# Fused rows in other engine orders with TensorE's part unrolled, and tables and first loads of a stage issued earlier

**Trace summary.** How to read it: one execution, slowest core, us unless ns; L and a number is a source line. 1 busy time by engine, 2 the same in 40 slices (tenths; PEclk the granted TensorE clock), 3 DMA queues, 4 the chain that set the end, 5 groups by cost and what they waited for, 6 DMA issues and landing times.

```text
span 2947.3 us, 68736 instructions
## 1 busy us (share of the span) xinstructions
PE 2735.2 (93%) x23808; PEld 2327.5 (79%) x23808; DVE 2028.5 (69%) x3898; ACT 1711.5 (58%) x4309; POOL 1416.4 (48%) x1338
## 2 busy tenths in 40 slices
PE   6998888994999999998799998899999999699998
PEld 5887777883788888887588887688888888588887
DVE  4665555654888888886565554788888888466664
ACT  3555445552777777776344442677777777344443
POOL 7666666665866666664200001866666666000000
PEclk9999999997999999999899999999999999799999
DMA  1000000012111111111211111111111111122221
GB/s 25 30 29 28 28 28 28 31 50 65 42 38 37 37 37 39 40 39 40 73 55 54 53 52 40 44 38 39 40 38 37 37 37 32 54 82 80 76 76 44
DMA packets 149258, 130.57 MB, mean 44 GB/s; under 512 B 23133, under 2 KB 147327, under 8 KB 149100
## 3 DMA queue, kind: packets, MB, share of 16 engines
q1 hardware_dynamic: 146796, 119.87, 13.5%
q0 software_dynamic: 2304, 8.47, 1.0%
HBM read 77.54 MB, written 50.33 MB: 43 GB/s over the span
## 4 chain that ended last, share of the span: by engine, by line
PE 67%; issue 4%; DMA 2%; POOL 1%; DVE 1%; ACT 1%; SPq 0%; DVEq 0%; POOLq 0%; ACTq 0%
PE const_banks L1202 6%; PE const_banks L1204 6%; PE const_banks L1203 6%; PE const_banks L1315 5%; PE const_banks L1317 5%; PE const_banks L1316 5%; PE const_banks L1284 5%; PE const_banks L1294 4%; PE const_banks L1269 4%; PE const_banks L1257 4%; PE const_banks L1329 2%; PE const_banks L1331 2%; PE const_banks L1330 2%; PE const_banks L1279 2%; PE const_banks L1246 2%
## 5 line engine op out<-in xcount | busy, mean ns | idle before, releaser
L873 POOL TENSOR_TENSOR attn_qk<-attn_rot_a,attn_rot_b 128x1024 f32<-128x1024 f32 x128 | 365.0, 2851 | 470.4 <-PE const_banks L1257 364.5
L937 ACT ACTIVATE attn_E<-const_banks,attn_nbias,attn_rn 128x128 f32<-128x128 f32 x1024 | 456.3, 471 | 3.9 <-DVE attn_nbias L1111 3.7
L879 POOL TENSOR_TENSOR attn_rn<-attn_ssm,const_neg_half 128x16 f32<-128x16 f32 x128 | 373.6, 2919 | 16.5 <-DVE attn_ssm L1101 5.5
L860 POOL TENSOR_TENSOR ffn_rstd<-ffn_var,const_neg_half 128x4 f32<-128x4 f32 x32 | 32.3, 1010 | 725.8 <-DVE ffn_var L1036 725.8
L1202 PE MATMUL const_banks<-weights_w_hi,attn_xT_hi 128*128 128x512 f32 x768 | 314.9, 410 | 4.7 <-DVE attn_rot_b L1082 4.1
L1315 PE MATMUL const_banks<-ffn_xT_hi,ffn_w_hi 128*128 128x512 f32 x704 | 283.6, 403 | 25.2 <-DVE ffn_gated L1135 21.6
L1204 PE MATMUL const_banks<-weights_w_hi,attn_xT_lo 128*128 128x512 f32 x768 | 303.1, 395 | 0.0
L1203 PE MATMUL const_banks<-weights_w_lo,attn_xT_hi 128*128 128x512 f32 x768 | 301.0, 392 | 0.0
L1135 DVE SCALAR_TENSOR_TENSOR ffn_gated<-const_banks,ffn_b_col,ffn_gate 128x512 f32<-128x512 f32 (+1 forms) x192 | 143.7, 748 | 225.1 <-ACT ffn_gate L1004 217.7
L1317 PE MATMUL const_banks<-ffn_xT_hi,ffn_w_lo 128*128 128x512 f32 x704 | 279.9, 398 | 0.0
L1316 PE MATMUL const_banks<-ffn_xT_lo,ffn_w_hi 128*128 128x512 f32 x704 | 279.8, 397 | 0.0
(11 more groups left out here) (171 smaller groups left out, 7945.9 us busy)
## 6 DMA issues: line engine op xcount, KB each, us to landing
attn_x_<-xa SPq DMA_DIRECT2D x128, 128.0 KB, 2.1
attn_x_res<-xa SPq DMA_DIRECT2D x128, 128.0 KB, 2.1
xb<-attn_x_new SPq DMA_DIRECT2D x128, 128.0 KB, 1.7
ffn_x_<-xb SPq DMA_DIRECT2D x32, 512.0 KB
h<-ident_h SPq DMA_DIRECT2D x64, 128.0 KB, 1.7
xa<-ident_n SPq DMA_DIRECT2D x64, 128.0 KB, 1.7
xa<-ffn_x_new SPq DMA_DIRECT2D x16, 512.0 KB, 3.6
ffn_add<-h SPq DMA_DIRECT2D x16, 512.0 KB, 7.0
```

The source lines that it names most:

```text
L873: pool.tensor_tensor(qk[:, slot].rearrange("p a n -> p (a n)"), rot_a[:].rearrange("p a h d -> p (a h d)"), rot_b[:].rearrange("p a h d -> ...
L879: pool.tensor_tensor(rn[:, slot], ssm[:], c["neg_half"][:], ALU.pow).then_inc(s["rn_done"], 1)
L937: last = act.activation(E[:, r, i], ps_s[:, r, i * P:(i + 1) * P], ACT.Exp, bias=nbias[:, r, i:i + 1], scale=rn[:, slot, h:h + 1], accum_o ...
```

**Old kernel.**

| | before |
|---|---|
| median of 3 runs | 2950.63 us (2949.73 to 2951.7) |
| the profiled execution | 2949.1 us, span 2947.3 us |
| mean granted TensorE clock | 0.974 |
| TensorE busy (matmul) | 2735.2 us, 93% of the span |
| VectorE, ScalarE, GpSimd busy | 69%, 58%, 48% |
| TensorE's share of the chain that ended last | 67%, and 4% issue |

**Computes.**

```python
# tokenizer: 128 patches of 16 samples per row, each with a mask of ones
xm = concat([x.reshape(64, 128, 16), ones], -1)              # 32 wide
h = silu(xm @ W_h + b_h) @ W_o + b_o + xm @ W_r + b_r        # hidden width 1024
# attention without weights, 16 heads of 16
n = layernorm(h); nc = n - mean over tokens
h = h + softmax(nc @ nc.T per head) @ n
# two layers on layernorm(h)
x = layernorm(h)
for l in range(2):
    s = shift_token(x)                                       # upper half from the token before
    q, k, v = split(s @ wqkv[l])                             # 8 heads of 64
    q, k = rotary_xpos(l2norm(q) * q_scale[l], l2norm(k) * k_scale[l])
    x = x + local_attention(q, k, v) @ wo[l]                 # window 128, causal
    s = layernorm(shift_token(x)) * ln_g[l] + ln_b[l]
    a, g = split(s @ w1[l] + b1[l])                          # 682 each
    x = x + (a * gelu(g)) @ w2[l] + b2[l]
return h + x
```

**Patch.**

- In the fused rows TensorE's steps are all written out (`loop=False`); the other engines keep the loop. The orders within a step are new on TensorE, VectorE, ScalarE and GpSimd. The turned maxima go to bank 4 (`ps_turn`) instead of bank 5, the turned tokens to bank 6 (`ps_hid`). ScalarE's copy of `h` is done one step later, its copy of `outT` one step earlier, at the end of the step.
- At the start the tokenizer's weights are loaded ahead of the tokens, four copies build `w_stack` instead of five, and waits stand just ahead of their first use.
- The tables and column constants (`Tables`) are loaded at step 8 of the fused rows, not at the start of the second block.
- Groups 0 and 1 of each feed-forward stage are loaded at steps 64 and 65 of attention (before: group 0 at step 67, group 1 in the next stage); the parts on group 0 stand one or more steps earlier, and the first hidden block is put into the last attention step. The first two rows of layer 1's attention are loaded at the end of layer 0's feed-forward stage. GpSimd splits a feed-forward weight piece in two steps.

VectorE's and GpSimd's new orders in the fused rows are left out of the diff.

```diff
--- before.py
+++ after.py
@@ -95,14 +95,15 @@
     return min(n, bound) if isinstance(n, int) else n
 
 
-def run_eights(eng, count, depth, body):
-
-    head = -(-(depth + 2) // 8) * 8
+def run_eights(eng, count, depth, body, loop=True):
+
+    head = -(-(depth + 2) // 8) * 8 if loop else count
     for t in range(head):
         body(t, t // 8, t % 8, lambda lag: 0 <= t - lag < count)
-    with eng.Fori(head // 8, count // 8) as i:
-        for u in range(8):
-            body(8 * i + u, i, u, lambda lag: True)
+    if loop:
+        with eng.Fori(head // 8, count // 8) as i:
+            for u in range(8):
+                body(8 * i + u, i, u, lambda lag: True)
     for t in range(count, count + depth):
         body(t, t // 8, t % 8, lambda lag: 0 <= t - lag < count)
...
@@ -196,21 +197,20 @@
 
             @block.sync
             def _(sp):
-                for g in range(2):
-                    load_x(sp, g, g)
-                sp.wait_ge(w_clear, 1)
                 sp.dma_start(w_in[0:2 * PATCH, 0:MID], W_h).then_inc(win_in, 16)
                 sp.dma_start(w_in[0:2 * PATCH, MID:NW], W_r).then_inc(win_in, 16)
+                sp.wait_ge(w_clear, 1)
                 sp.dma_start(w_in[2 * PATCH:2 * PATCH + 1, 0:MID], b_h.rearrange("(a n) -> a n", a=1)).then_inc(win_in, 16)
                 sp.dma_start(w_in[2 * PATCH:2 * PATCH + 1, MID:NW], b_r.rearrange("(a n) -> a n", a=1)).then_inc(win_in, 16)
                 sp.dma_start(w_in[2 * PATCH + 1:ROWS_W, MID:NW], b_o.rearrange("(a n) -> a n", a=1)).then_inc(win_in, 16)
+                load_x(sp, 0, 0)
                 sp.dma_start(wo[:], W_o.rearrange("(k p) n -> p k n", p=P)).then_inc(wo_in, 16)
 
-                sp.wait_ge(win_split, 2)
-                one = 3 * PATCH
-                for row, src in ((0, w_in_hi[0:PATCH]), (PATCH, w_in_lo[0:PATCH]), (2 * PATCH, w_in_hi[0:PATCH]),
-                                 (one, w_in_hi[PATCH:ROWS_W]), (one + PATCH + 2, w_in_lo[PATCH:ROWS_W])):
+                for done, row, src in ((1, 0, w_in_hi[0:PATCH]), (1, 2 * PATCH, w_in_hi[:]), (2, PATCH, w_in_lo[0:PATCH]),
+                                       (2, 2 * PATCH + ROWS_W, w_in_lo[PATCH:ROWS_W])):
+                    sp.wait_ge(win_split, done)
                     sp.dma_start(w_stack[row:row + src.shape[0], :].bitcast(F32), src.bitcast(F32)).then_inc(stacked, 16)
+                load_x(sp, 1, 1)
 
                 def body(t, i, u, on):
...
@@ -218,6 +218,8 @@
                         g = 2 * i + u // 4
                         need(sp, x_lo, g - 1)
                         load_x(sp, g, u // 4)
+                    if isinstance(t, int) and t == 8:
+                        tables.load(sp)
                     if on(STORE):
                         _, slot = turn_slot(i, u, STORE, 4)
                         b = t - STORE
...
@@ -257,7 +258,8 @@
 
                 pool.affine_select(out=c["causal"][:], in_=c["causal"][:], compare_op=ALU.is_ge, fill=MASKED, base=0,
                                    pattern=[[0, 4], [-1, P]], channel_multiplier=1).then_inc(made, 1)
-                pool.wait_ge(stacked, 80)
+                tables.clear(pool)
+                pool.wait_ge(stacked, 64)
                 pool.wait_ge(wo_split, 2)
...
@@ -329,12 +332,12 @@
                     act.activation(th[:, half], ps_hid, ACT.Tanh, scale=0.5).then_inc(tanh_done, 1)
 
                 def body(t, i, u, on):
-                    if on(TURN):
-
-                        b = t - TURN
-                        need(act, s["outT_ps"], b + 1)
-                        need(act, s["out_ps"], b)
-                        act.activation(outT[:], ps_turn, ACT.Copy).then_inc(s["outT_ready"], 1)
+                    if on(STAT):
+
+                        b = t - STAT
+                        need(act, h_ps, b + 1)
+                        need(act, s["h2_done"], b - 7)
+                        act.activation(h[:, (u - STAT) % 8], ps_h, ACT.Copy).then_inc(h_done, 1)
                     if on(STORE):
 
                         b, (turn, slot) = t - STORE, turn_slot(i, u, STORE, 4)
@@ -353,39 +356,38 @@
                         g = 2 * i + u // 4
                         need(act, xT_ps, g + 1)
                         need(act, xT_used, g - 1)
-                        act.activation(xT[:, u // 4], ps_five[0:STACK], ACT.Copy).then_inc(xT_ready, 1)
+                        act.activation(xT[:, u // 4], ps_hid[0:STACK], ACT.Copy).then_inc(xT_ready, 1)
+                    if on(SCORE):
+
+                        b = t - SCORE
+                        need(act, s["mT_ps"], b + 1)
+                        need(act, s["shifted"], b)
+                        act.activation(topT[:], ps_turn[:, 0], ACT.Copy).then_inc(s["mT_ready"], 1)
                     if on(4):
                         tanh(t, 0)
                     if on(SCORE):
-
-                        b = t - SCORE
-                        need(act, s["mT_ps"], b + 1)
-                        need(act, s["shifted"], b)
-                        act.activation(topT[:], ps_five[:, 0:P], ACT.Copy).then_inc(s["mT_ready"], 1)
                         for g in range(2):
                             need(act, s["shifted"], b + 1)
                             need(act, s["outT_ps"], b - 1)
                             act.activation(E[:, (u - SCORE) % 2, 2 * g:2 * g + 2], ps_S[:, 2 * g:2 * g + 2], ACT.Exp
                                            ).then_inc(s["exp_done"], 1)
-                    if on(OUT):
-
-                        b = t - OUT
-                        need(act, h_ps, b + 1)
-                        need(act, s["h2_done"], b - 7)
-                        act.activation(h[:, (u - OUT) % 8], ps_h, ACT.Copy).then_inc(h_done, 1)
                     if on(4):
                         tanh(t, 1)
+                    if on(WEIGH):
...
@@ -509,38 +518,39 @@
                     if on(CENT):
 
                         b, (_, slot) = t - CENT, turn_slot(i, u, CENT, 4)
+                        if isinstance(t, int) and b == 0:
+                            pe.wait_ge(pads, 5)
+                            pe.wait_ge(sel_made, 4)
                         need(pe, s["norm"], b + 1)
                         need(pe, s["outT_ready"], b - 2)
                         for j in range(4):
                             last = pe.matmul(ps_turn[:, j], v1[:, slot, 4 * j:4 * j + 4].rearrange("p h d -> p (h d)"),
                                              centre[:], start=True, stop=True)
                         last.then_inc(s["cT_ps"], 1)
-                    if on(OUT):
-                        row_out(t, i, u, 0, 4)
                     if on(0) and u % 4 == 3:
 
                         g = 2 * i + u // 4
                         need(pe, x_lo, g + 1)
                         need(pe, xT_ready, g)
-                        need(pe, s["att_done"], t - DONE + 1)
+                        need(pe, hid_done, 2 * (t - 4))
                         for r in range(GROUP):
-                            last = pe.transpose(ps_five[0:STACK, r * P:(r + 1) * P], x_stack[:, u // 4, r].bitcast(F32),
+                            last = pe.transpose(ps_hid[0:STACK, r * P:(r + 1) * P], x_stack[:, u // 4, r].bitcast(F32),
                                                 c["ident"][:])
                         last.then_inc(xT_ps, 1)
+                    if on(OUT):
+                        row_out(t, i, u, 0, 4)
                     if on(4):
                         hidden(t, i, u, 0)
                     if on(SCORE):
 
                         b = t - SCORE
                         need(pe, s["max_done"], 2 * b + 2)
-                        need(pe, s["att_done"], t - DONE + 1)
-                        need(pe, s["mT_ready"], b)
-                        if u % 4 == 3:
-                            need(pe, xT_ready, min_int(2 * i + u // 4 + 1, GROUPS))
-                        pe.transpose(ps_five[:, 0:P], top[:].rearrange("p k w -> p (k w)"), c["ident"][:]
+                        need(pe, s["cT_ready"], min_int(t - CENT + 1, ROWS))
+                        need(pe, s["outT_ready"], b - 1)
+                        pe.transpose(ps_turn[:, 0], top[:].rearrange("p k w -> p (k w)"), c["ident"][:]
                                      ).then_inc(s["mT_ps"], 1)
                     if on(OUT):
-                        row_out(t, i, u, 4, 5)
+                        row_out(t, i, u, 4, 6)
                     if on(SCORE):
 
                         b = t - SCORE
@@ -552,11 +562,14 @@
                                                  stop=(j == 3), skip_group_check=True)
                         last.then_inc(s["shifted"], 1)
                     if on(OUT):
-                        row_out(t, i, u, 5, KM)
+                        row_out(t, i, u, 6, KM)
+                    if on(4):
+                        hidden(t, i, u, 1)
                     if on(WEIGH):
 
                         b, (_, slot) = t - WEIGH, turn_slot(i, u, WEIGH, 4)
```

(196 more changed lines are left out.)

112 lines of the change are left out of this document (47 added, 65 removed).

**Outcome.** Run time went down by 4.5%.

| | before | after |
|---|---|---|
| median | 2950.18 us (2949.71 to 2951.7, 4 runs) | 2817.24 us (2815.47 to 2817.91, 4 runs) |
| ratio, 95% interval | | 0.9548 (0.9531 to 0.9564) |
| span of the profiled execution | 2947.3 us | 2813.7 us |
| mean granted TensorE clock | 0.974 | 0.989 |

What follows compares the result with a forecast made beforehand. The prediction took TensorE to bound the kernel nearly everywhere. Its terms, 22 + 9 + 8 + 9 + 4 + 4 + 4 + 36 = 96 us, less a few for overlap, gave 2860 us, range 2832 to 2892.

Steps and rivals of the forecast that it cites:

- Loop turns: Fused rows: writing TensorE's part out removes 22.4 us of waits, once per loop turn, and returns 9 us of lost clock.
- The new orders in a row: Fused rows: new banks and orders attack TensorE's waits for outT and xT, 16 us together; 8 us counted.
- First x: Between fused rows and attention: TensorE waits 20.3 us for x, queued behind eighteen table loads; 9 us to gain.
- The two joins into feed-forward: Attention to feed-forward: earlier loads save 18 of 25 us waited for ffn_xn and ffn_gated per join, 36 for two.
- weight splitting in smaller pieces: Weight splitting on GpSimd: smaller pieces should return some 4 us of its waits.
- Layer 1's first rows: Start of layer 1: loading its first row earlier gives up to 4 us.
- The start: Kernel start, where the first tokens are turned at 15.8 us: the change gives about 4 us.
- The counter-case: Fused rows: h's activation one row later leaves centring waiting 1.8 us in 64 rows, costing 115 us; slower given 0.03.
- Overlap: Whole kernel: gains overlap, so a few us are taken off the 96 us sum.

**Why the prediction missed its range.**

The main cause of the 133 us is that TensorE stopped stalling in the fused rows: 72.5 us of the gain lie between their first and last score matmul. With TensorE's part written out alone the kernel took 2918.4 us, against 2949.17, so the loop's turns were about 31 us. With the old orders put back the kernel took 2857.98 us, against 2817.24, so the new orders and banks within a row were about 41 us on top of that. The forecast of 2860 us had 39 us for both together. The remaining 60 us lie at the joins. The share of each depends on what is already there: with only the loop put back and the new orders kept, the kernel took 2832.72 us, so the loop was then worth 15.5 us and not 31.

- **Loop turns, 22 us of holes and 9 us of clock: right with the old orders.** 31 forecast, 30.8 measured with the loop written out alone; the granted clock from 160 to 640 us rose from 0.97 to 1.00, and 7.1 us of the gain lie in the rows right after the holes. The Trainium skill, Runtime: NRT & Kernel Launch, section Instruction fetch mechanics, says that a taken branch to code outside the fetch window stalls until the code is fetched; the trace agrees as far as it goes, since the holes stood at the loop's back edge, the profile shows nothing that released them, and they vanished with the branch. That code was being fetched is not shown.
- **The new orders in a row, 8 us: wrong, and the step that failed.** It took two waits in the profile's list of TensorE's waits, for `outT` (ScalarE's copy of the transposed attention output) and for `xT` (its copy of the transposed tokens), 16 us together, as all that the orders could give, and counted half. The orders gave 40.7 us. That stalls come from the orders was right; the largest of them it did not count: TensorE transposes the row maxima of the scores, ScalarE copies the result, and TensorE waits for the copy. With that copy put back behind a tanh, and three output matmuls fewer between the transposes and the matmuls that need the copy, the kernel took 2848.0 us, 30.8 us more, or 0.53 us a row. With the second hidden matmul of a row put back to the step's end, so that the tanh ahead of the copy of `outT` comes late, it took 2826.88 us, 9.6 us more, or 0.21 us. Together that is the whole 0.74 us by which a common row's period fell, from 9.38 to 8.64 us; every fourth row fell by 1.1 us, and no run sets apart the 0.4 us that this leaves, some 5 us in all by estimate (0.4 us in 14 rows).
- **Why the list gave too little.** A matmul's span in the profile reaches past the start of the next: after the change a hidden matmul is shown with 0.40 us where 0.23 us pass to the next start. So a short stall behind it counts mostly as busy. In the row before, 0.52 us pass at the same place, 0.29 us more, and the matmuls' list has no wait there. Three places in a row lost time in this way: 0.29 us at the transposes of the maxima, 0.20 us at the matmuls that need their copy, 0.24 us at the centring matmuls. The first two are one stall: with the copy behind the tanh it is 1.33 us from the hidden matmul to the matmuls that need the copy, even where the maxima come early, and it was 1.32 us before. The Trainium skill, Perfetto Trace Analysis, section Tensor Engine Instruction, says that the end of a matmul is estimated, not observed; the spans here, which overlap by 0.17 us, are in line with that.
- **The trace before did show the maxima, in two places that the forecast left out.** The matmuls' list from 40 to 680 us has the copy of the turned maxima (L364), and the weight loads (PEld) from 80 to 560 us have both steps in most rows. Each line gives the total, the times and the longest wait in us:

```profile
PE const_banks L551 <- ACT ident_topT L364: 4.9, 16, 0.5
...
PEld const_banks L540 <- DVE ident_top L416: 18.0, 36, 0.9
PEld const_banks L551 <- ACT ident_topT L364: 15.3, 47, 0.7
```

In the kernel after, neither step is in the weight loads' list of that stretch. Weight loads overlap the matmuls, so their 33 us are a sign of where to look and not a size.
- **The bank.** The other bank for the maxima is what lets their copy come early: without it, all else as after, the kernel took 2840.34 us, and 0.46 us more in three rows of four. The three don't add up (64 us against 41): putting back the bank and putting back the copy delay the same step.
- **First x, 9 us: about right.** The table loads left the queue and the stretch to the first transposes fell by 7.9 us. A wait of 11.3 us for x remains: it is loaded at 622.6 us, behind the last stores of the fused rows.
- **The two joins into feed-forward, 36 us, and weight splitting in smaller pieces, 4 us: a little low.** The stretches across them fell by 20.1 and 25.9 us, 46 us against 40; no run sets the two terms apart. The forecast took the waits of the first join, 13.3 and 12.1 us, for both; at the second they were 11.3 and 9.5 us. The blocked queue that it held 7 us back for at each join was there: two loads of 11.62 and 14.52 us at the first (11.83 and 14.53 at the second), and a new wait for VectorE of 6.5 us (6.2 us).
- **Layer 1's first rows, 4 us:** 5.7 measured.
- **The start, 4 us: missed.** The first tokens were turned at 8.85 instead of 15.77 us and the first hidden matmul ran at 13.80 instead of 17.50, yet the first score matmul stood at 48.25 against 48.17. With the old orders put back it stood at 46.58, so 1.7 us of the earlier start are lost again to the new orders while the pipeline fills.
- **The counter-case,** that copying h one row later would make centring wait in every row and lead to 2970 us, did not come: TensorE waits for the normalised row three times from 40 to 610 us, 4.5 us in all.
- **Overlap.** A few us were taken off the sum of 96 because gains might overlap. Two of them did: the loop's turns were worth 31 us with the old orders and 15.5 us with the new ones, as said above. The range was missed because the orders gave far more than 8 us.

**What to carry to other kernels.**

Where TensorE's matmuls are short, measure the period between equal instructions and compare it with the same matmuls back to back; the list of the matmuls' waits showed 17 of 41 us here, and a busy share of 95% still held 8% of the row. Read the waits of the weight loads too: they named the two steps that the matmuls' list showed rarely. A small copy that TensorE waits for should stand ahead of a long activation in the in-order queue, with independent matmuls between its source and its use, and a bank that nobody else is still reading makes that possible. Stalls in one dependent chain don't add: test each order by putting it back alone, and all by putting them back together.

**What was unexpected.**

- The cost of a turn of TensorE's loop depends on the order of the work: between the first and last score matmul, four turns took 29.3 us with the old orders (holes of up to 5.7 us, and 7.1 us in the rows after them) and 15.7 us with the new (holes of up to 3.0 us). The loop has 1096 matmuls a turn in both. The cause is not settled.
- Two loads of a group of rows held SyncE's queue for 11.62 and 14.52 us, so a load issued early is paid by the small transfers behind it: a wait of TensorE of 6.5 us at one join and 6.2 us at the other.
